# Projection pieces between score visits as four 32-column matmuls side by side

## The edit

Where a Q, K, V or O piece was one matmul of 128 weight columns into 128 rows of the bank, it is now four matmuls, each with 32 of the columns into 32 of the rows, with the same moving operand. V and O pieces are changed everywhere, and Q and K pieces where `4` is handed in; in the feed-forward stretch and ahead of the first iteration Q and K stay whole.

```diff
+            def strips(n):
+                return [slice(k * (P // n), (k + 1) * (P // n)) for k in range(n)]
+
-            def project_q(t, to):
+            def project_q(t, to, n=1):
                 for c in range(CT):
-                    last = nc.tensor.matmul(to, wq[:, c, t * P:(t + 1) * P], xnT[:, c, :],
-                                            start=(c == 0), stop=(c == CT - 1))
+                    for k in strips(n):
+                        last = nc.tensor.matmul(to[k, :], wq[:, c, t * P:(t + 1) * P][:, k], xnT[:, c, :],
+                                                start=(c == 0), stop=(c == CT - 1))
...
             def project_v(i, to):
                 for kk, kc in enumerate(V_PIECES[i]):
                     for c in range(CT):
-                        last = nc.tensor.matmul(to[:, kk * D:(kk + 1) * D], ctx_s[:, c, kc * P:(kc + 1) * P],
-                                                wv[:, c, :], start=(c == 0), stop=(c == CT - 1))
+                        for k in strips(4):
+                            last = nc.tensor.matmul(to[k, kk * D:(kk + 1) * D], ctx_s[:, c, kc * P:(kc + 1) * P][:, k],
+                                                    wv[:, c, :], start=(c == 0), stop=(c == CT - 1))
...
             def project_o(a, c, to):
                 for m in range(2):
-                    last = nc.tensor.matmul(to[:, m * D:(m + 1) * D],
-                                            attnT[:, c, (2 * a + m) * P:(2 * a + m + 1) * P], wo[:, c, :],
-                                            start=(c == 0 and m == 0), stop=(c == CT - 1 and m == 1),
-                                            skip_group_check=True)
+                    tokens = attnT[:, c, (2 * a + m) * P:(2 * a + m + 1) * P]
+                    for k in strips(4):
+                        last = nc.tensor.matmul(to[k, m * D:(m + 1) * D], tokens[:, k], wo[:, c, :],
+                                                start=(c == 0 and m == 0), stop=(c == CT - 1 and m == 1),
+                                                skip_group_check=True)
...
-                    project_k(0, bank[0])
+                    project_k(0, bank[0], 4)
...
-                    project_q(0, bank[1])
+                    project_q(0, bank[1], 4)
...
-                    project_q(1, bank[1])
+                    project_q(1, bank[1], 4)
...
-                    project_k(1, bank[1])
+                    project_k(1, bank[1], 4)
...
-                    project_k(2, bank[1])
+                    project_k(2, bank[1], 4)
...
-                    project_k(3, bank[1])
+                    project_k(3, bank[1], 4)
```

More of the change, by code:

```diff
@@ L295, in transpose_x, with project_k @@
                 last.then_inc(tx_ready, 1)
-            def project_q(t, to):
+            def strips(n):
+                return [slice(k * (P // n), (k + 1) * (P // n)) for k in range(n)]
+            def project_q(t, to, n=1):
                 for c in range(CT):
-                    last = nc.tensor.matmul(to, wq[:, c, t * P:(t + 1) * P], xnT[:, c, :],
-                                            start=(c == 0), stop=(c == CT - 1))
+                    for k in strips(n):
+                        last = nc.tensor.matmul(to[k, :], wq[:, c, t * P:(t + 1) * P][:, k], xnT[:, c, :],
+                                                start=(c == 0), stop=(c == CT - 1))
                 last.then_inc(q_ready, 1)
-            def project_k(i, to):
+            def project_k(i, to, n=1):
                 half, t = divmod(i, CT)
                 for c in range(CT):
-                    last = nc.tensor.matmul(to, wk[:, c, t * P:(t + 1) * P], ctx_s[:, c, half * S:(half + 1) * S],
-                                            start=(c == 0), stop=(c == CT - 1))
+                    for k in strips(n):
+                        last = nc.tensor.matmul(to[k, :], wk[:, c, t * P:(t + 1) * P][:, k],
+                                                ctx_s[:, c, half * S:(half + 1) * S],
+                                                start=(c == 0), stop=(c == CT - 1))
                 last.then_inc(k_ready, 1)
```

## The program it belongs to

```python
# x (8,512,256), ctx (8,1024,256), 16 heads of 16 channels
q = layernorm(x) @ Wq.T + bq          # per batch 512 x 256
k = ctx @ Wk.T + bk                   # 1024 x 256
v = ctx @ Wv.T + bv                   # 1024 x 256
p = softmax(0.25 * q_h @ k_h.T + mask)    # per head 512 x 1024
x = x + concat_h(p @ v_h) @ Wo.T + bo
h = gelu(layernorm(x) @ (alpha1 * sign(w1)).T + b1)   # hidden width 1024
x = x + h @ (alpha2 * sign(w2)).T + b2
```

## Baseline

| | |
|---|---|
| Time, median of three runs | 781.79 us (781.09 to 782.67) |
| Time of the profiled execution | 782.75 us |
| Its span | 781.0 us |
| PE matmul busy | 746.1 us, 96%, 4626 records |
| PE weight load busy | 378.3 us, 48%, 4626 records |
| DVE busy | 465.6 us, 60% |
| ACT busy | 601.3 us, 77% |
| Records of V, O, K, Q pieces on PE | 256, 128, 128, 64 |

### Profiler output for the unedited kernel

One profiled execution on the slowest core, in us unless ns is written; L12 is line 12 of the kernel. 1 busy time (PEld: TensorE's weight loads), 2 busy tenths in 40 slices (PEclk: granted clock), 3 DMA queues, 4 the chain that ended last, 5 costly groups with the idle time before them and its releaser, 6 DMA issues.

```text
span 781.0 us, 13576 instructions
## 1 busy us (share of the span) xinstructions
PE 746.1 (96%) x4626; PEld 378.3 (48%) x4626; DVE 465.6 (60%) x936; ACT 601.3 (77%) x679; POOL 16.9 (2%) x21
## 2 busy tenths in 40 slices
PE   9899899999999999999999999999999999988895
PEld 6633244364434734347443554437444473433485
DVE  5451376357844587357772677635884468625775
ACT  3389678967888688885888778886788868899763
POOL 0000000000000000000000000000000000000000
PEclk9899999999999999999999999999999999999998
DMA  9993489334891368603894248923587037861001
GB/s 272 172 224 86 86 198 168 90 52 130 169 172 43 54 171 186 154 16 67 182 192 107 38 126 173 152 75 54 141 198 145 0 54 187 179 159 43 1 1 56
DMA packets 42190, 93.15 MB, mean 119 GB/s; under 512 B 10928, under 2 KB 23728, under 8 KB 38832
## 3 DMA queue, kind: packets, MB, share of 16 engines
q1 hardware_dynamic: 42032, 92.52, 53.8%
q10 hardware_dynamic: 128, 0.26, 0.3%
HBM read 38.21 MB, written 4.19 MB: 54 GB/s over the span
## 4 chain that ended last, share of the span: by engine, by line
issue 96%; PE 2%; DVE 1%; POOL 0%; ACT 0%; POOLq 0%; ACTq 0%
PE slot L372 1%; PE bank L383 1%; POOL rstd L281 0%; PE slot L383 0%; DVE ctx_s L898 0%; DVE x_parts L1025 0%; DVE ctx_s L1045 0%; DVE ctx_s L1056 0%; POOLq L283 0%; ACT hf L753 0%; DVE h_parts L1039 0%; ACT h_parts L760 0%; PE bank L328 0%; ACT x_parts L747 0%; POOLq L281 0%
## 5 line engine op out<-in xcount | busy, mean ns | idle before, releaser
L743 ACT ACTIVATE probs<-slot 128x1024 f32<-128x1024 f32 x512 | 488.3, 1027 | 76.7 <-PE slot L348 56.5
L359 PE MATMUL bank<-probs,v_aug 128*32 128x512 f32 x2048 | 241.1, 599 | 1.5 <-DVE k_split L929 1.5
L348 PE MATMUL slot<-q_stack,k_stack 64*128 64x512 f32 x1024 | 191.8, 456 | 20.6 <-ACT probs L743 17.3
L348 PEld LDWEIGHTS slot<-q_stack,k_stack 64*128 64x128 f32 x1024 | 84.1, 186 | 172.0 <-ACT probs L743 128.7
L359 PEld LDWEIGHTS bank<-probs,v_aug 128*32 128x32 f32 x2048 | 56.6, 109 | 125.3 <-issue 99.3
L753 ACT ACTIVATE hf<-slot,b_s,alpha 128x512 f32<-128x512 f32 x64 | 49.1, 777 | 34.7 <-DVE h_parts L1034 28.3
L372 PE MATMUL slot<-x_parts,w_sign 128*128 128x512 f32 x256 | 72.3, 414 | 0.7 <-DVE x_parts L1025 0.7
L313 PE MATMUL bank<-wv,ctx_s 128*128 128x256 f32 x256 | 67.4, 403 | 0.0
L383 PEld LDWEIGHTS slot<-w_sign,h_parts 128*128 128x128 f32 x448 | 58.7, 188 | 5.5 <-DVE h_parts L1034 2.2
L383 PE MATMUL slot<-w_sign,h_parts 128*128 128x256 f32 x448 | 61.3, 284 | 0.0
L306 PE MATMUL bank<-ctx_s,wk 128*128 128x512 f32 x112 | 53.7, 601 | 1.6 <-DVE q_split L922 0.9
(11 more groups left out here) (125 smaller groups left out, 558.3 us busy)
## 6 DMA issues: line engine op xcount, KB each, us to landing
k_stack<-k_split SPq DMA_DIRECT2D x200, 128.0 KB, 4.6
q_stack<-q_split SPq DMA_DIRECT2D x252, 64.0 KB, 2.8
stage<-in_mask SPq DMA_DIRECT2D x16, 512.0 KB, 4.1
xnT<-in_mask SPq DMA_DIRECT2D x16, 512.0 KB, 5.6
ctx_s<-in_ctx_t SPq DMA_DIRECT2D x7, 1024.0 KB, 5.0
k_stack<-k_split SPq DMA_DIRECT2D x112, 64.0 KB, 2.3
xn<-in_x SPq DMA_DIRECT2D x9, 512.0 KB, 3.5
y<-in_x SPq DMA_DIRECT2D x7, 512.0 KB, 4.6
```

The costliest lines, as they stand in the source:

```text
L348: last = nc.tensor.matmul(slot[e % 3][:, a * S:(a + 1) * S], k_stack[ROWS * a:ROWS * (a + 1), p, kc * P:(kc + 1) * P], q_stack[ROWS * a:RO ...
L359: last = nc.tensor.matmul(bank[g % 2][32 * h:32 * h + 32, :], v_aug[:, kc, g % 2, (g // 2) * GH + h, :], probs[:, e % 8, (h % 2) * S:(h % ...
L743: nc.scalar.activation(probs[:, e % 8, :], slot[e % 3][:], ACT.Exp, scale=SCALE).then_inc(exp_done, 1)
```

## Expected

TensorE is busy 96% of the span, but ScalarE was taken to set the pace in most places the change touches. Savings of 1.2 us in the iterations and 0.1 us in the tail gave 781.8 - 1.3 = 780.5 us, range 777.0 to 784.0.

## Measured

The kernel needs nearly the same time, 0.48% less.

The changed kernel took 777.88 us (median of five executions, 777.30 to 779.02), against 781.79 us (five executions, 781.09 to 782.67): ratio 0.9952, 95% interval 0.9937 to 0.9966.

What follows compares the result with a forecast made beforehand.

Steps and rivals of the forecast that it cites:

- the largest of the three chances: Whole kernel: faster by over 0.2% at 0.42, against 0.38 for within 0.2% and 0.20 for slower by over 0.2%.
- The pieces in the iterations: Steady iterations: about two pieces of nine pay 0.08 us each, 7 to 8 times, 1.2 us in all.
- The price of a piece: A whole-width V piece of two chunks, 1.93 us, gets about 0.08 us shorter in strips, from a shorter first weight load.
- ScalarE absorbs most of it: Six pieces with three scores on each side: the third score behind waits for exponentials, so a shorter piece only lengthens that wait.
- two pieces of nine: Per iteration, the last V chunks and V piece 1, between two scores and two, pay 0.08 us each.
- Nine paying pieces: If the third score is not really held, all nine pieces pay, near 5 us, which sets the range's lower end.
- The two O pieces of the tail: In the tail, two O pieces in strips add a gain of 0.1 us or so.
- The feared loss: Four weight loads per round no longer hide at 256 columns: V and O pieces grow 0.3 us each, ending near 790 us.

## Looking back

### Why the prediction was right on the direction and short on the size

- **Outcome.** 780.5 us was forecast, in a range of 777.0 to 784.0 us; 777.88 us came. The kernel is faster, as the largest of the three chances had it, by 3.9 us in the first comparison and by about 2.4 us in the longer one (0.9969, 0.9952 to 0.9987), where 1.3 us was forecast. The gain has two parts. The pieces in the iterations give about what was forecast for them: at full clock 1.2 us from the first scores to the last batch's last transposes, half of it in the five periods of the loop and half in the first and last batch. The rest hangs, as far as the runs show, on the two V pieces ahead of the first iteration, which the forecast left out: with these two put back to whole width the kernel took 780.53 us, ratio 1.0010 (0.9990 to 1.0030).
- **The price of a piece was right.** It was taken as 0.08 us, from the value steps, which already ran in strips. A V piece of two chunks went from 1.93 to 1.86 us, one of a single chunk from 1.06 to 1.00 us. The reason given, a shorter first weight load, fits the rows but was not varied alone: a weight load of the V pieces takes 194 ns on average before, with 128 columns, and 109 ns after, with 32. The Trainium skill, "TensorE: Matmul & The Clock Gate", section "LDWEIGHTS (loading the stationary operand)", has the time of a weight load go by its columns, columns / 1.2 ns; as an estimate by it, 128 and 32 columns are 80 ns apart, and the rows' 85 ns agree. The weight loads in the two pages:

```profile
L313 PEld LDWEIGHTS bank<-wv,ctx_s 128*128 128x128 f32 x256 | 46.5, 194 | 17.4 <-issue 12.5
```

```profile
L320 PEld LDWEIGHTS bank<-wv,ctx_s 128*32 128x32 f32 x1024 | 29.3, 109 | 27.6 <-issue 12.3
```

- **That ScalarE absorbs most of it was right, and is shown.** The forecast had two pieces of nine pay and the others wait for ScalarE. Around a V piece with three scores on each side both traces take 3.88 us, and the third score's weight loads wait 0.40 us for an exponential where they waited 0.24. Over an iteration 0.12 to 0.13 us is left (92.27 to 92.15 us) where the forecast had 0.16, and a kernel with strips only in the two V pieces that stand between two scores and two had the same 92.15 us. Nine paying pieces would have given near 0.6 us per iteration.
- **A part of the sum was missing: the start.** The two V pieces ahead of the first iteration were given no price, since nothing of them stood on a path that the rows showed. They got no faster themselves: from their start to the next group's, 2.73 us in place of 2.60. But behind them, in the profiled pair, TensorE waited 1.31 us for the first q_stack (the queries as the scores read them, written by DMAs) instead of 2.85, and kept full clock where it had run about 6 us at half clock: 4.1 us by the first value steps, of which a stretch at half clock near 688 us took some 1.7 back.
- **Where the shorter wait comes from.** With strips in those two pieces alone the wait was 1.6 us; with strips everywhere else it was 2.7 us. The strips put 18 more matmul instructions ahead, and the first 16 KB packet of the instruction queue then lies at 15 to 17 us instead of 22 to 24 us, when q_stack is written. With no strips but 18 matmuls more at the very start, 24 short ones in place of six, the packet lay at 17 to 18 us and the wait was 1.7 us. So in these traces the shorter wait goes with the number of instructions, not with the shape of the matmuls. The reverse is not shown: nine instructions less in the changed kernel moved the packet only to 18 to 19 us, and the wait stayed at 1.4 us. How the fetch holds the writes up was not seen packet by packet. The Trainium skill, "Runtime: NRT & Kernel Launch", section "Instruction fetch mechanics", has instructions come in blocks of 16 KiB and the cost of crossing one mostly hidden; the size agrees, and these runs add that the wait for DMA writes was longer where the packet lay among them.
- **How the wait becomes time is only partly settled.** Executions with a mean clock of 0.991 or less, among the slowest, were 28 of 99 in the three kernels with the packet late (before, strips everywhere but early, strips in two pieces of an iteration) and 2 of 51 in the kernels with it early (changed kernel in two comparisons, strips early alone, 18 matmuls more, nine instructions less); the bound was drawn after the runs. That goes with the start. But strips at the start alone gave 0.9989 (0.9967 to 1.0012), the 18 matmuls 0.9997 (0.9977 to 1.0017), and eight more dummy matmuls ahead of the first scores, which cut the wait to 0.30 us, 1.0008 (0.9986 to 1.003): no gain clear of the scatter. In the traces of the first two the value steps wait 1.0 and 2.1 us more for a K piece some 70 us in, which gives back time won at the start; the changed kernel has no such wait. What stays open is how the remaining 1 to 1.5 us divides between the wait, the clock behind it and such later waits.
- **The tail had the wrong sign.** The two O pieces of the tail were to gain 0.1 us. There O stands between whole-width work, and the first one takes 1.86 us to the start of the next group, where it took 1.64, and 2.91 us instead of 2.78 to the start of the group behind that. From the first feed-forward group of the tail to the one behind its transposes, with both O pieces between, it takes 18.15 us instead of 17.89: a loss of 0.3 us. TensorE's timeline, before and after:

```profile
739.54 1.99 PE L319 MATMUL bank<-wo,attnT 128*128 128x256 f32 x8 [0.46 <-DVE attnT L993]
741.18 1.30 PE L383 MATMUL slot<-w_sign,h_parts 128*128 128x256 f32 x8
```

```profile
735.78 1.93 PE L328 MATMUL bank<-wo,attnT 128*32 128x256 f32 x32 [0.45 <-DVE attnT L1001]
737.64 1.21 PE L391 MATMUL slot<-w_sign,h_parts 128*128 128x256 f32 x8
```

- **The feared loss did not come.** It was that 256 columns are too few to hide four weight loads per round, at 0.3 us per V and O piece. Between scores a V piece of 32 records took 1.86 us, less than the 1.93 us of 8 whole ones; between whole-width work a smaller loss did come, as in the tail.
- **How much was the sample.** Five executions against five gave 3.9 us, twelve against twenty-three 2.0 us in the medians and 2.4 us by the ratio. The changed kernel's five had a mean clock of 0.9948 and its twelve 0.9935, so the clock favoured it in the first comparison; of the five of the kernel before only one has its clock on record, at 0.990. Near full clock the gain is smaller: seven executions of the kernel before at a mean clock of 0.997 had a median of 778.4 us, and seven with strips everywhere, some with other dummies, 777.3 us. One pair of traces at full clock, both kernels with eight dummy matmuls more, has 1.3 us between the spans. That this is the forecast's 1.3 us is luck: 0.57 us of it stood ahead of the first changed instruction, and 0.5 us was lost behind the last batch.

### What to carry to other kernels

Before adding up a saving over all its places, look for the wait that ends last behind each: here two places of nine paid, and the other seven only waited longer for ScalarE. A change that adds instructions also moves the fetches of instructions, so compare the two starts before the steady state. And when a kernel's executions differ by several microseconds with the clock, read a gain of 1 us from the period of a loop and not from a few times.

### What was not expected of the hardware

- Half clock followed an idle TensorE, but not each time: before, it sat idle from about 26.1 to 28.95 us and ran at 0.50 until about 35 us; with strips in the two early pieces alone it was idle for 1.63 us and the clock fell to 0.50 behind the first scores; with 18 matmuls more at the start and no strips it was idle for 1.67 us and the clock stayed at 1.00. Over all executions the mean clock went from 0.990 to 0.997, and the kernel before took 778.4 us (median of 7 executions at 0.997) to 783.3 us (19 at 0.990).
- The same shape of matmul is cheaper or dearer by its neighbours. Between scores a piece in strips is 0.07 us shorter than a whole one; between whole-width matmuls of the feed-forward net it is 0.22 us longer to the next start (1.86 against 1.64 us) and 0.13 us to the one behind that.
- Weight loads of 32 columns for different strips overlap: in the value steps eight of them stand in 0.16 us, where one takes 109 ns. Before:

```profile
300.08 0.16 PEld L359 LDWEIGHTS bank<-probs,v_aug 128*32 128x32 f32 x8 [0.24 <-issue]
```
